# Another order of moments, powers and row sends in a 16-batch audio tower with routed experts

## What was changed

VectorE takes the moments of h directly after `attn`, ahead of the routing, and takes r1's moments with their shift together ahead of h2. GpSimd takes the powers of r2 and h one after the other, and r1's power ahead of the ninth send. Of the ten sends of a step, seven stay ahead of the bias addition, one follows the power of h, one the power of r1, and the last follows the power of h2; in step B + 2 the groups are 3, 1, 5 and 1 in place of 3, 0, 4 and 3.

```diff
--- before.py
+++ after.py
@@ -404,7 +404,7 @@
 
             def step(i, par):
 
-                cuts = (3, 3, 7) if isinstance(i, int) and i == B + 2 else (7, 8, 9)
+                cuts = 4 if isinstance(i, int) and i == B + 2 else 8
                 if isinstance(i, int) and i == 1:
                     pool.wait_ge(s["weights_loaded"], WEIGHTS)
                 b = i - 5
@@ -419,7 +419,7 @@
                     nc.gpsimd.tensor_tensor(dest[:], dest[:], dest_step[:], ALU.add).then_inc(s["dest_ready"], 1)
                     pool.wait_ge(s["consts_ready"], CONSTS)
                     need(pool, s["dest_set"], b + 1)
-                    send(b, 1 - par, 0, cuts[0])
+                    send(b, 1 - par, 0, cuts - 1)
                 b = i - 1
                 if live(b):
 
@@ -428,39 +428,39 @@
                     need(pool, s["src_ready"], b + 1)
                     hb = t3(hkeep[:, bass.ds(b * TP, TP)])
                     nc.gpsimd.tensor_tensor(hb, hb, bc(be2_bc), ALU.add).then_inc(s["hb_ready"], 1)
+                b = i - 3
+                if live(b):
+
+                    inv_std(b, mv_2, rstd_2, "r2", s["n2_ready"])
+                b = i
+                if live(b):
+
+                    inv_std(b, mv_h, rstd_h, "h", s["src_ready"])
                 b = i - 5
                 if live(b):
 
-                    send(b, 1 - par, cuts[0], cuts[1])
-                b = i - 3
-                if live(b):
-
-                    inv_std(b, mv_2, rstd_2, "r2", s["n2_ready"])
-                b = i - 5
-                if live(b):
-
-                    send(b, 1 - par, cuts[1], cuts[2])
-                b = i
-                if live(b):
-
-                    inv_std(b, mv_h, rstd_h, "h", s["src_ready"])
+                    send(b, 1 - par, cuts - 1, cuts)
                 b = i - 3
                 if live(b):
 
                     need(pool, s["n2_ready"], b + 1)
                     nc.gpsimd.tensor_tensor(t3(n2[:]), t3(n2[:]), bc(g2_bc), ALU.mult).then_inc(s["n2g_ready"], 1)
+                b = i - 1
+                if live(b):
+
+                    inv_std(b, mv_1, rstd_1, "r1", s["n1_ready"])
                 b = i - 5
                 if live(b):
 
-                    send(b, 1 - par, cuts[2], 10)
-                b = i - 1
-                if live(b):
-
-                    inv_std(b, mv_1, rstd_1, "r1", s["n1_ready"])
+                    send(b, 1 - par, cuts, 9)
                 b = i - 3
                 if live(b):
 
                     inv_std(b, mv_3, rstd_3, "h2", s["n3_ready"])
+                b = i - 5
+                if live(b):
+
+                    send(b, 1 - par, 9, 10)
 
             pipeline(pool, step)
 
@@ -822,6 +822,12 @@
                         last = nc.vector.tensor_tensor(attn[:, t0 * 128:(t0 + n) * 128].rearrange("p (t h e) -> p t h e", h=H, e=DH), ps,
                                                        z[:, 1, t0:t0 + n, :].unsqueeze(3).broadcast_to([128, n, H, DH]), ALU.mult)
                     last.then_inc(s["attn_ready"], 1)
+                b = i
+                if live(b):
+
+                    dve.wait_ge(s["consts_ready"], CONSTS)
+                    need(dve, s["h_kept"], b + 1)
+                    moments(b, kept(b), stats_h, mv_h, s["stats_h_done"], s["h_moments"])
                 b = i - 4
                 if live(b):
 
@@ -853,12 +859,6 @@
                 b = i
                 if live(b):
 
-                    dve.wait_ge(s["consts_ready"], CONSTS)
-                    need(dve, s["h_kept"], b + 1)
-                    moments(b, kept(b), stats_h, mv_h, s["stats_h_done"], s["h_moments"])
-                b = i
-                if live(b):
-
                     need(dve, s["src_transposed"], b - 1)
                     normalise(b, [tile(src[:, par, :], t) for t in range(NT)], pair(psA, 0, 1), mv_h, rstd_h, s["h_rstd"], s["src_ready"])
                 b = i - 1
@@ -866,6 +866,10 @@
 
                     need(dve, s["proj_done"], b + 1)
                     moments(b, pair(psB, 0, 1, 256), stats_1, mv_1, s["stats_1_done"], s["r1_moments"])
+                b = i - 1
+                if live(b):
+
+                    shift(b, mv_1, rstd_1, shift_1, "r1", s["n1_ready"])
                 b = i - 3
                 if live(b):
 
@@ -879,10 +883,6 @@
                     dve.wait_ge(s["consts_ready"], CONSTS)
                     need(dve, s["h2_ready"], b + 1)
                     moments(b, kept(b), stats_3, mv_3, s["stats_3_done"], s["h2_moments"])
-                b = i - 1
-                if live(b):
-
-                    shift(b, mv_1, rstd_1, shift_1, "r1", s["n1_ready"])
                 b = i - 4
                 if live(b):
 
```

## The computation

```python
h = conv(x)                                  # (16, 623, 128), decaying filter of 128 taps
src = layernorm(h)                           # "h" in the kernel
q, k = elu(src @ Wq + bq) + 1, elu(src @ Wk + bk) + 1
attn = (q @ (k.T @ v)) / (q @ k.sum(0)) @ Wo + bo          # by head, 8 heads
x1 = layernorm(src + attn) * g1 + be1        # "r1"
x2 = layernorm(x1 + relu(x1 @ W1 + b1) @ W2 + b2) * g2 + be2   # "r2"
h = h + x2
y = layernorm(h)                             # "h2"
w, e = softmax(top2(y @ router_w.T + router_b))
h = h + sum(w[k] * expert[e[k]](y) for k in range(2))
```

## Where the time went without the edit

| | |
|---|---|
| time, median of 3 runs | 827.48 us (827.28 to 829.14) |
| the profiled execution | 827.28 us, span 825.1 us |
| busy share of the span | TensorE 76%, VectorE 68%, GpSimd 63%, ScalarE 51% |
| GpSimd, sends of the first part (L402) | 160 instructions, 189.0 us busy, 1181 ns each |
| GpSimd, powers of r2, r1 and h2 (L390) | 48 instructions, 63.4 us busy, 1322 ns each |
| GpSimd, powers of h (L390) | 16 instructions, 19.2 us busy, 1197 ns each |
| chain that ended last | GpSimd 37%, issue 19%, VectorE 18%, TensorE 15% |

### One profiled run, no edit

The page is one execution under the profiler, slowest core; times in us unless marked ns, Lnnn a source line. Parts: engine busy times, 40 slices in busy tenths (PEclk is TensorE's granted clock), DMA queues, the critical chain, the costliest instruction groups (busy, mean ns, idle before and its releaser), DMA issues.

```text
span 825.1 us, 17516 instructions
## 1 busy us (share of the span) xinstructions
PE 630.9 (76%) x4777; PEld 576.2 (70%) x4777; DVE 558.9 (68%) x2148; ACT 420.7 (51%) x1014; POOL 520.4 (63%) x572
## 2 busy tenths in 40 slices
PE   2668788888778887888877734399999999999300
PEld 1557587777767777777766533299999999999300
DVE  3355778777787677776766356277777777777365
ACT  1225566667566676567655521155555555555200
POOL 2111035787778877788776777267878777777500
PEclk9979899999999999999999955599999999999755
DMA  4600001111110111110000112323333333332399
GB/s 108 178 19 2 18 20 30 32 41 48 44 38 27 46 47 39 57 37 29 25 22 20 33 32 72 83 76 90 95 94 92 90 90 90 90 95 81 106 366 319
DMA packets 76151, 60.22 MB, mean 73 GB/s; under 512 B 11554, under 2 KB 69684, under 8 KB 76116
## 3 DMA queue, kind: packets, MB, share of 16 engines
q1 hardware_dynamic: 52980, 33.51, 14.9%
q0 software_dynamic: 12416, 21.20, 7.6%
q10 hardware_dynamic: 10720, 5.11, 2.1%
HBM read 32.43 MB, written 27.28 MB: 72 GB/s over the span
## 4 chain that ended last, share of the span: by engine, by line
POOL 37%; issue 19%; DVE 18%; PE 15%; DMA 6%; ACT 3%; SPq 1%; DVEq 1%; POOLq 1%; ACTq 0%
POOL yrows L473 14%; POOL xrows L402 13%; DVE stats L730 4%; DMA fc1T<-yrows 3%; PE psA L1259 3%; PE psB L1259 3%; DVE src L747 3%; PE psC L1270 3%; POOL rstd L390 3%; POOL hkeep L430 2%; POOL rstd_h L390 2%; POOL turns L471 2%; DVE mv L735 2%; DVE stats_h L730 2%; DVE hkeep L875 1%
## 5 line engine op out<-in xcount | busy, mean ns | idle before, releaser
L402 POOL DMA_INDIRECT xrows<-n3x,slot_i x160 | 189.0, 1181 | 49.0 <-issue 47.2
L473 POOL DMA_INDIRECT yrows<-n3x,hidT x164 | 162.6, 991 | 37.8 <-issue 25.8
L660 ACT ACTIVATE n3x<-attn,hidT 128x128 f32<-128x128 f32 x164 | 57.0, 394 | 90.9 <-DVE attn L973 90.9
L990 DVE COPY fc_now<-fc1T 128x512 f32 x164 | 65.4, 440 | 51.5 <-issue 51.4
L390 POOL TENSOR_TENSOR rstd<-mv,neg_half 128x5 f32<-128x5 f32 x48 | 63.4, 1322 | 45.6 <-DVE mv L735 45.2
L1054 PE MATMUL psC<-x1T,w 128*128 128x320 f32 x256 | 88.5, 451 | 0.6 <-ACT x1T L543 0.3
L1259 PE MATMUL psA<-km,fc_now 128*128 128x128 f32 x656 | 88.0, 278 | 0.0
L1259 PE MATMUL psB<-km,fc_now 128*128 128x128 f32 x656 | 87.5, 277 | 0.0
L1270 PE MATMUL psC<-tail,srcT 128*128 128x128 f32 x656 | 86.7, 275 | 0.0
L504 ACT ACTIVATE hidT<-psC,cols 128x320 f32<-128x320 f32 x128 | 64.9, 550 | 40.6 <-PE psC L1054 40.5
L1061 PE MATMUL psC<-w,hidT 128*128 128x128 f32 x640 | 81.9, 275 | 0.0
(11 more groups left out here) (216 smaller groups left out, 1373.6 us busy)
## 6 DMA issues: line engine op xcount, KB each, us to landing
hidT<-xrows SPq DMA_DIRECT2D x164, 65.0 KB
xin<-in_x SPq DMA_DIRECT2D x16, 375.0 KB
hidT<-yrows SPq DMA_DIRECT2D x8, 640.0 KB, 7.8
fc1T<-yrows SPq DMA_DIRECT2D x8, 640.0 KB, 8.6
yrows<-n3x,hidT POOLq DMA_INDIRECT x164
xrows<-n3x,slot_i POOLq DMA_INDIRECT x160, 2.7
out<-src ACTq DMA_DIRECT2D x8, 256.0 KB, 6.9
out<-srcT ACTq DMA_DIRECT2D x8, 256.0 KB, 7.6
```

Of the source, the lines that this page charges most:

```text
L402: pool.indirect_dma_start(xrows[:, :], bass.IndirectOffsetOnAxis(slot_i[0:n, par, k, t:t + 1], 0), n3x[0:n, par, k, t, :], None, compute_o ...
L473: pool.indirect_dma_start(yrows[:, :], bass.IndirectOffsetOnAxis(xj[:, r, v, D + 1:].bitcast(i32), 0), yj[:, r, v, :], None, compute_op=AL ...
L660: last = nc.scalar.activation(yj[:, r, v, :], y_b[:, 1 - q, v, :], ACT.Copy, scale=xj[:, r, v, D:D + 1])
L990: last = nc.vector.tensor_copy(fc1_now[:, q, v, :], fc1T[:, bass.ds(e * (2 * HID), 2 * HID)])
```

## Timing with the edit

Run time went up by 7.1%.

The changed kernel takes 885.75 us (median of 4 runs, 881.18 to 892.15) against 827.38 us before: 1.071 times as long (95% interval 1.063 to 1.078), 58 us more. The profiled execution has a span of 881.3 us; the number of instructions is the same, 17516, and the sends of the first part did not get slower to issue (180.9 us in all, 189.0 us before).

What follows compares the result with a forecast made beforehand. No engine was full; VectorE and GpSimd handing work to each other set the step. -2.15 + 1.8 + 2.7 - 1.8 = +0.55 us over about 11 steps, 6 us, less 2 to 3 us early, gave 831 us (815 to 846, 8 in 10).

Steps and rivals of the forecast that it cites:

- The mechanism: Last normalisation of a full step: it waits until all ten sends land; the early last send was free, 5.67 us ahead.
- The late send lengthens the way: From h2's moments to the last normalisation: 1.2 + 0.2 + 2.9 = 4.3 us instead of about 1.6, 2.7 us more.
- 1.8 us back: Full step, while VectorE stands: ScalarE and TensorE run ahead, shrinking waits for `xs` and most of `z`, about 1.8 us.
- two waits gone: VectorE in a full step: waits for the powers of r2 and h vanish, about 2.15 us a step.
- one new: Before the addition making h2: `shift_1` waits for its power, queued behind GpSimd's multiplication of n2, about 1.8 us.
- The drain is untouched: Steps after the last batch has entered: a run of sends on GpSimd, claimed to stay unchanged.
- the steps before the first send: Start of the kernel, before any send: claimed to win 2 to 3 us.
- the expert half is untouched: Expert half of the kernel: claimed to stay unchanged.
- +0.55 us: Each of about 11 full steps: sum -2.15 + 1.8 + 2.7 - 1.8, 6 us in all.
- The other side of the forecast: Full steps: a lone send lands in 2.3 us, TensorE's waits vanish, 1 us gained each, about 815 us; faster 0.33.

## Looking back

### Why the prediction was wrong

The measured time, 885.8 us, lies 55 us above the 831 us that was forecast and outside the range; slower was the likelier side, at 0.50.

The main cause: the normalisation at the end of a step writes the buffer that the ten sends of the step read, and waits until they have landed. The change puts the last of them behind h2's power, so that its landing stands between two pieces of VectorE's own chain, 4.9 us a step on average (53.7 us in 11 steps). With this one send put back to an early place and all else left as changed, the kernel took 815.1 us, 70.7 us less. With this send alone moved late in the kernel before, it took 865.4 us, 36.7 us more.

Where VectorE's step goes, in us, mean of ten full steps of each trace (a step is the time between two starts of GpSimd's first instruction of a step with sends):

| | before | changed | changed, tenth send early | before, tenth send late |
|---|---|---|---|---|
| step | 26.22 | 31.01 | 25.54 | 29.74 |
| wait for the landing of the sends | 0 | 4.98 | 0.37 | 5.23 |
| wait for h's power | 1.40 | 0 | 0.09 | 1.40 |
| wait for r2's power, or r1's in the new order | 0.74 | 1.81 | 2.02 | 0 |
| wait for ScalarE's `xs` | 0.76 | 0 | 0 | 0 |
| waits for TensorE (`kvm`, `logits`, `z`) | 2.52 | 2.50 | 2.10 | 2.66 |
| wait for the kept h | 0 | 0.59 | 0.59 | 0 |
| VectorE's own instructions | 19.49 | 20.10 | 19.35 | 19.41 |
| gaps between them | 1.31 | 1.03 | 1.02 | 1.04 |

- *The mechanism: a send issued early is free, a send issued late lies on the path.* Right. The two runs just told show it from both sides.
- *The late send lengthens the way from h2's moments to the normalisation by 2.7 us, with a landing of 2.9 us.* The term that failed first: VectorE waited 4.98 us, 2.3 us more than was put in. 2.9 us is the median of ten sends and another transfer; the send in question is the one of 111 rows. In the trace of the kernel before, asked send by send, the tenth takes 3.6 to 4.3 us and the eighth and ninth, of 128 rows, 2.3 to 2.9 us. In its new place it also meets the load of x, which starts after TensorE has transposed the batch, and takes 3.9 to 6.8 us, 4.96 us in the mean of nine steps. With a tile of 128 rows as the last the kernel took 866.9 us, 19 us less, and its landing was 2.4 us once x was loaded.
- *While VectorE stands, ScalarE and TensorE run ahead, and the waits for `xs` and most of that for `z` shrink: 1.8 us back.* This failed too; 0.2 us came back. The wait for `xs` did go (0.76 us a step), but 0.59 us for the kept h is new, and the waits for TensorE stayed. TensorE could not run ahead: the next piece in its fixed order, the router's transposes, reads the very `n3x` that is late. In the step from 226.85 to 256.71 us of the changed kernel it stood idle 5.96 us, its granted clock fell to half, and its first products came back slow: the transposes took 1.32 us and q took 2.34 us, where the kernel before needed 0.71 and 1.34 us. And the wait for `z` had little to give in any case: it is 1.60 us a step before and 1.59 us in the kernel with the tenth send early, where VectorE hardly waits for the sends (0.37 us a step). Its products read `qm`, which VectorE itself makes just before; in the step above `qm` was ready at 235.46, and the products ran from 235.86 for 1.32 us. The row of `xs` in the kernel before, which the forecast used and did not show:

```profile
322.15 1.00 DVE L775 SCALAR_TENSOR_TENSOR u<-xs,ntau_k 128x750 f32<-128x750 f32 x1 [0.76 <-ACT xs L526]
```

- *The rest of the change: two waits gone, -2.15 us, and one new, +1.8 us a step.* Right in size (-2.14 and +1.81 us). Freed of the late send, the new order brings the step from 26.2 to 25.5 us and the kernel to 815.1 us, 13.6 us below the 828.7 us that the kernel before took beside it.
- *The drain is untouched, and the steps before the first send win 2 to 3 us.* Both wrong. The drain, the last steps after the last batch has entered, took 91.4 us where it took 82.2 us, with the same wait in it (20.2 us in four steps, 3.0 us before), and 79.4 us with the tenth send early. The first steps won 0.1 us. That the expert half is untouched was right.

By step, +0.55 us was forecast and +4.79 us measured. Of the 4.2 us between them, 2.3 us are the wait for the landing and 1.6 us the give-back that did not come. The last 0.3 us are 0.6 us more in VectorE's own instructions less 0.3 us of gaps. One instruction alone accounts for more than these 0.6 us: the second of those that write `kvm` took 1089 ns in the mean where it took 261 ns before; why is open. Ten such steps are 42 us of the 55 us, the drain is 9 us, and the first steps are the 2 to 3 us that did not come.

The late send costs 5.5 us a step on the new order and 3.5 us on the old one. On the old order its stall swallows two other waits, for `xs` and for r2's power, 1.50 us together, which the new order had removed already. In the drain it costs 12.0 us on the new order (91.4 against 79.4 us) and 4.9 us on the old (87.1 against 82.2 us).

The other side of the forecast was a kernel of 815 us, by a landing of 2.3 us and the end of TensorE's waits. The new order reaches that time only without the late send, so the agreement of the two numbers is chance.

The page "DMA: Bandwidth & Descriptors" of the Trainium skill, section "Why a DMA increments its semaphore by 16 and not by 1", states that a transfer runs on the largest number of engines up to 16 that divides the slowest dimension of both its sides, with an exception on trn2 for some direct copies, which keep 16. With the rows as that dimension this gives 16 engines for 128 rows and, as an estimate from the page, 3 for 111. The traces agree as far as they go: in the kernel before the 111 rows land 1.0 to 2.0 us later than the 128 rows of the eighth and ninth send of the same step, and need 96 packets spread over about 1.4 us against 32 packets within 0.3 us. Which engines they were was not read out.

### What to carry to other kernels

When an instruction moves that does not wait for its own result, look up who waits for its completion, and from which step: a transfer is as long on the path as its landing, not as its issue. Price it by that very transfer, asked alone, at the place to which it goes, and not by the median of its line. Before counting on another engine to use a stall, read the next piece in its own order: if that piece waits for the stalled result, it gives nothing back. Ask too whether a wait is for work that starts only from the waiting engine's own result: such a wait does not shrink when the other engine gets ahead. Here one send moved to where its engine stood idle turned 7% slower into 2% faster.

### What the runs showed of the hardware

- In the kernel before, the tenth send of a step (a scatter of 111 rows) takes 1.42 us to issue and 3.6 to 4.3 us to land; the eighth and ninth, of 128 rows, take 0.98 to 1.04 us and 2.3 to 2.9 us. Here fewer rows cost more. Earlier in a step 128 rows took up to 1.5 us to issue, and up to 4.6 us to land beside a load. The two stretches after such sends (333.5 to 335.9 us, 128 rows; 340.6 to 344.9 us, 111 rows) hold:

```profile
DMA packets 32, 0.07 MB, mean 28 GB/s; under 512 B 16, under 2 KB 16, under 8 KB 32
```

```profile
DMA packets 96, 0.06 MB, mean 14 GB/s; under 512 B 81, under 2 KB 81, under 8 KB 96
```

- With a 128-row send as the last of the step, it landed in 2.4 us in the two steps without the load of x and in 3.3 to 5.4 us in the seven with it; in one of these the load took 22.8% of the DMA engines' time.
- The granted clock in the changed kernel, in a step in which TensorE stood idle for 5.96 us (us, busy, then PEclk):

```profile
224.50:226.50 2.00, 0.00 (x0) 0.00 (x0) 0.00 (x0) 0.66 (x2) 1.55 (x2) 0.75 0.28 85
228.50:230.50 2.00, 2.00 (x7) 1.73 (x8) 1.88 (x2) 0.61 (x2) 1.70 (x2) 0.50 0.10 33
234.50:236.50 2.00, 2.00 (x16) 1.84 (x17) 1.12 (x3) 0.87 (x2) 2.00 (x2) 1.00 0.00 0
```

It falls from 2.4 to 1.2 GHz during the idle time and is still there in the next stretch of full work, from 228.5 to 230.5 us. With the router's transposes moved behind q, three idle times of 1.71, 2.37 and 2.55 us with short work between them brought the clock down too: it was at half from 240.4 to 247.8 us, over the products for which VectorE waits, and the kernel took 902.5 us. "TensorE: Matmul & The Clock Gate" of the Trainium skill, "Part 1: The HAM clock gate", gives the same two levels and idleness as the reason; this case's windows agree.
